# An attention and mixture kernel: TensorE's loop written out, two tiles moved in the sums, more output buffers, fewer row scores ahead

## The edit

TensorE's program of attention is written out for all 16 groups as ScalarE's is. In chunk 3, tile 11 goes from the DMA's list to GpSimd's, and tile 12 from GpSimd's to those that TensorE sums itself. There is an output buffer for each of the four chunks in place of two; with that, "Y" waits for an earlier GpSimd multiplication in place of an earlier store. In the first group 30 row scores are made ahead, the rest of the 84 among the tiles of its first three chunks, so that by chunk 3 as many are done as before.

```diff
-ADDS = [[0, 1, 2, 3], [0, 3, 5, 6, 7], [0, 3, 5, 6, 8, 9, 10, 11], [0, 3, 5, 6, 8, 10, 12]]
-DMA_ADDS = [[], [1, 2, 4], [1, 2, 4, 7], [1, 2, 4, 7, 9, 11]]
-REST = [[], [], [], [13, 14, 15]]
+ADDS = [[0, 1, 2, 3], [0, 3, 5, 6, 7], [0, 3, 5, 6, 8, 9, 10, 11], [0, 3, 5, 6, 8, 10, 11]]
+DMA_ADDS = [[], [1, 2, 4], [1, 2, 4, 7], [1, 2, 4, 7, 9]]
+REST = [[], [], [], [12, 13, 14, 15]]
...
+FIRST_DUE = [(0, 30), (T_OFF[1], 62), (T_OFF[2], 118), (T_OFF[3], rows_due(T_OFF[3]))]
+
+def rows_due_first(t):
+    for (t0, k0), (t1, k1) in zip(FIRST_DUE, FIRST_DUE[1:]):
+        if t0 <= t <= t1:
+            return k0 + (t - t0) * (k1 - k0) // (t1 - t0)
+
-def stage(c):
+def stage(c, due):
...
-        for k in range(rows_due(t), rows_due(t + 1)):
+        for k in range(due(t), due(t + 1)):
...
-STAGES = [stage(c) for c in range(CPB)]
+STAGES = [stage(c, rows_due) for c in range(CPB)]
+FIRST_STAGES = [stage(c, rows_due_first if c < CPB - 1 else rows_due) for c in range(CPB)]
...
-FIRST_ROWS = [k for k in range(LEAD) if ROWS[k] != ("M", CPB - 1)]
+FIRST_ROWS = [k for k in range(rows_due_first(0)) if ROWS[k] != ("M", CPB - 1)]
...
-        o_sb = [sb(f"o_sb{i}", [P, CH]) for i in range(2)]
+        o_sb = [sb(f"o_sb{i}", [P, CH]) for i in range(CPB)]
...
-        o_stored = [sem(f"a_o_stored{i}") for i in range(2)]
+        o_stored = [sem(f"a_o_stored{i}") for i in range(CPB)]
...
-            over_stages(pe, run)
+            over_stages_once(run)
...
                     elif kind == "Y":
-                        act.wait_ge(o_stored[cc % 2], n.lin(32, 16 * (cc // 2) + 16 - 32 * back))
+                        if cc >= 2 or not (first_group(n) or n.lin(1, -back) == 0):
+                            act.wait_ge(norm_ready, n.lin(CPB, cc - 1 - CPB * back))
                         nc.scalar.activation(l_sb[cc % 2][:, :], cols_ps[cols_slot(AT_Y[cc])][:, :], ACT.Copy) \
                             .then_inc(probs_ready, 1)
                     elif kind == "O":
-                        act.wait_ge(o_stored[cc % 2], n.lin(32, 16 * (cc // 2) + 16 - 32 * back))
+                        act.wait_ge(o_stored[cc], n.lin(16, 16 - 16 * back))
                         act.wait_ge(values_done, n.lin(NVG, J_OFF[cc + 1] // PER_VISIT - back * NVG))
-                        nc.scalar.activation(o_sb[cc % 2][:, :], o_ps[:, :], ACT.Copy).then_inc(chunk_copied, 1)
+                        nc.scalar.activation(o_sb[cc][:, :], o_ps[:, :], ACT.Copy).then_inc(chunk_copied, 1)
```

More of the change, by code:

```diff
@@ L717, in over_stages @@
             for c in range(PEEL):
-                run(Step(0, 0), c, [op for op in STAGES[c] if not of_group_before(op)])
+                run(Step(0, 0), c, [op for op in FIRST_STAGES[c] if not of_group_before(op)])
             with engine.Fori(0, NPAIR - 1) as pair:
@@ L738, in over_stages_once @@
                 for c in range(CPB):
-                    run(Step(g // 2, g % 2), c, [op for op in STAGES[c] if not (g == 0 and of_group_before(op))])
+                    run(Step(g // 2, g % 2), c, [op for op in (STAGES if g else FIRST_STAGES)[c]
+                                                   if not (g == 0 and of_group_before(op) or g == NG - 1 and of_group_after(op))])
             for c in range(PEEL):
@@ L873, in run @@
                             sp.dma_start(dst[bass.ds(n.lin(1, -back), 1), :, cc * CH:(cc + 1) * CH].squeeze(0),
-                                         o_sb[par][:, :]).then_inc(o_stored[par], 16)
+                                         o_sb[cc][:, :]).then_inc(o_stored[cc], 16)
             over_stages(sp, run)
-            for s in range(2):
-                sp.wait_ge(o_stored[s], 16 + 16 * (CPB * NG // 2))
+            for s in range(CPB):
+                sp.wait_ge(o_stored[s], 16 + 16 * NG)
             sp.wait_ge(gw_loaded, 16 * NW)
@@ L911, in run @@
                         wait_apart(pool, l_spread[cc % 2], n.lin(32 * NREP, 16 * NREP * (cc // 2 + 1) - 32 * NREP * back), passed_pool)
-                        nc.gpsimd.tensor_tensor(o_sb[cc % 2][:, :], o_sb[cc % 2][:, :], l_sb[cc % 2][:, :], ALU.mult) \
+                        nc.gpsimd.tensor_tensor(o_sb[cc][:, :], o_sb[cc][:, :], l_sb[cc % 2][:, :], ALU.mult) \
                             .then_inc(norm_ready, 1)
```

## The computation

```python
xn = layernorm(x)
q, k, v = xn @ wq, xn @ wk, xn @ wv          # 32, 8, 8 heads of 32
k, v = repeat(k, 4), repeat(v, 4)            # each key head serves 4 query heads
scores = einsum('bihd,bjhd->bhij', q, k) * SCALE
scores = where(causal, scores, finfo.min)
out = einsum('bhij,bjhd->bihd', softmax(scores), v).reshape(b, s, NH * HD)
s = out @ wo
p, i = top_k(softmax(xn @ W_router.T), 2)    # weights w of the experts, renormalised
h = einsum('td,erd->ter', xn, lora_A)
g = silu(xn @ W_base.T + b_base + einsum('ter,eor,te->to', h, lora_B, w) * 2.0)
return x + s * g
```

## Where the time went without the edit

| what | us |
|---|---|
| median of 3 runs | 3578.84 |
| lowest, highest | 3575.22, 3588.54 |
| profiled execution, its own time | 3588.89 |
| its span | 3587.1 |
| TensorE busy | 3328.6 (93%) |
| VectorE busy | 1889.7 (53%) |
| ScalarE busy | 1443.8 (40%) |
| GpSimd busy | 1371.6 (38%) |

### Its profile

How to read it: one execution, slowest core, us unless ns; L and a number is a source line. 1 busy time by engine, 2 the same in 40 slices (tenths; PEclk the granted TensorE clock), 3 DMA queues, 4 the chain that set the end, 5 groups by cost and what they waited for, 6 DMA issues and landing times. The chain is left out here.

```text
span 3587.1 us, 59110 instructions
## 1 busy us (share of the span) xinstructions
PE 3328.6 (93%) x17920; PEld 2219.9 (62%) x17920; DVE 1889.7 (53%) x4622; ACT 1443.8 (40%) x2658; POOL 1371.6 (38%) x565
## 2 busy tenths in 40 slices
PE   6999999799989988989999998999999699999999
PEld 5888888554545544544554554554554488877887
DVE  5333332676666666766766666676673222223333
ACT  3122121165655555655655555565565210100100
POOL 0000000075665665766766675676577100000000
PEclk9999999699999999999999999999999899999999
DMA  6555544356556556656656655655565454435554
GB/s 223 160 163 180 160 153 135 89 125 130 128 122 135 126 119 138 135 122 133 141 119 136 135 125 121 139 130 121 130 153 130 138 172 137 133 126 190 193 190 172
DMA packets 285847, 511.84 MB, mean 143 GB/s; under 512 B 41120, under 2 KB 156832, under 8 KB 263584
## 3 DMA queue, kind: packets, MB, share of 16 engines
q1 hardware_dynamic: 260256, 333.04, 31.5%
q0 software_dynamic: 23040, 167.78, 23.2%
q10 hardware_dynamic: 2304, 7.87, 0.6%
HBM read 205.03 MB, written 134.74 MB: 95 GB/s over the span
## 5 line engine op out<-in xcount | busy, mean ns | idle before, releaser
L890 POOL TENSOR_TENSOR added<-added,probs 128x2048 f32<-128x2048 f32 (+3 forms) x320 | 1182.5, 3695 | 806.8 <-PE o_ps L961 772.5
L1067 DVE TENSOR_REDUCE row_max<-rows_ps 128x1 f32<-128x512 f32 x1536 | 996.3, 683 | 417.6 <-PE rows_ps L923 415.9
L1043 ACT ACTIVATE probs<-cols_ps 128x512 f32<-128x512 f32 x1728 | 921.7, 609 | 324.1 <-PE cols_ps L1005 296.9
L1071 DVE CUSTOM_DVE_ANT_0 masked_rows<-rows_ps,tri 128x128 bf16<-128x128 f32 (+3 forms) x1024 | 485.0, 482 | 228.3 <-PE rows_ps L923 225.3
L1005 PE MATMUL cols_ps<-q_st,k_st 97*128 97x512 f32 x1248 | 530.3, 432 | 54.7 <-ACT dma_added L1043 54.1
L923 PE MATMUL rows_ps<-k_st,q_st 96*128 96x512 f32 (+3 forms) x1536 | 536.5, 382 | 24.7 <-DMA q_st<-scratch_q_hi 16.9
L961 PE MATMUL o_ps<-probs,v_st 128*32 128x512 f32 (+3 forms) x4224 | 434.1, 528 | 0.0
L1005 PE MATMUL cols_ps<-q_st_last,k_st 97*128 97x512 f32 x928 | 388.7, 433 | 34.5 <-issue 30.3
L1005 PEld LDWEIGHTS cols_ps<-q_st,k_st 97*128 97x128 f32 x1248 | 242.0, 194 | 225.6 <-issue 106.9
L923 PE MATMUL rows_ps<-k_st,q_st_last 96*128 96x512 f32 (+3 forms) x1024 | 373.8, 390 | 1.9
L923 PEld LDWEIGHTS rows_ps<-k_st,q_st 96*128 96x128 f32 x1536 | 302.5, 198 | 116.9 <-DVE row_max L1067 49.2
(11 more groups left out here) (113 smaller groups left out, 3912.3 us busy)
## 6 DMA issues: line engine op xcount, KB each, us to landing
dma_added<-probs POOLq DMA_DIRECT2D x160, 1024.0 KB, 7.7
q_st<-scratch_q_hi SPq DMA_DIRECT2D x96, 256.0 KB, 6.9
x_sb<-in_x SPq DMA_DIRECT2D x32, 512.0 KB, 4.0
scratch_xt_hi<-xt_hi SPq DMA_DIRECT2D x32, 512.0 KB, 6.1
scratch_xt_lo<-xt_lo SPq DMA_DIRECT2D x32, 512.0 KB, 6.8
scratch_q_hi<-out_hi SPq DMA_DIRECT2D x64, 256.0 KB, 2.4
scratch_q_lo<-out_lo SPq DMA_DIRECT2D x64, 256.0 KB, 2.9
l_sb<-scratch_l_inv SPq DMA_DIRECT2D x256, 64.0 KB, 5.0
```

The lines of the kernel that those rows point to most:

```text
L890: nc.gpsimd.tensor_tensor(total[:, :, q0:CH], total[:, :, q0:CH], probs_of(c, j)[:, :, q0:CH], ALU.add).then_inc(pool_added, 1)
L1043: nc.scalar.activation(probs_of(c, j)[:, :, i * P:(i + 1) * P], cols_ps[cols_slot(AT_T[t])][:, :].rearrange("p (h q) -> p h q", h=NREP), A ...
L1067: nc.vector.tensor_reduce(into, bank[:, :], AX.X, ALU.max).then_inc(rows_free, 1)
L1071: nc.vector.tensor_tensor_reduce(masked_rows[rows_slot(k)][:, 0:keys], bank[:, 0:keys], tri[:, CH - keys:CH], 1.0, MASKED, ALU.add, ALU.ma ...
```

## Measured

New time over old: 0.9687, so faster.

The changed kernel takes 3468.22 us (median of 4 runs, 3466.9 to 3473.21) against 3580.36 us for the kernel before, run beside it: ratio 0.9687, 95% interval 0.9666 to 0.9708, so 112 us less. Forecast were 3409 us, 170 us less, in a range of 3360 to 3480 us: the measured time lies inside it, near its slow end.

A forecast was written before the change was run, and what follows sets the result against it. TensorE was taken to bound the kernel in attention. The terms, 30 + 53 + 50 + 58 + 8 - 10 = 189 us, less 19 us given back, left 170 us: 3409 us, between 3360 and 3480 us.

The forecast's parts named there:

- the three stops: TensorE in attention: loop's turns 30 us, output-buffer store 53 us, row sums of chunk 3 awaiting DMA additions 50 us, less.
- new waits behind the fixed latencies of denominators and additions: Attention: these latencies stay as TensorE speeds up, so some should surface as new waits; 19 us given back.
- the clock: Lower clock behind each of TensorE's 34 waits in attention: 1.7 us each, 58 us less.
- the tile that TensorE now sums: Attention: one more tile per group, four matmuls of 0.16 us in 16 groups, 10 us more.
- the shorter front of the first group: First group of attention: front shrinks by 54 row scores, 27 us, but most must still be made; 8 us less net.
- The way to a slower kernel: TensorE's written-out program, fetched throughout, stops 5 us at each of 64 chunks: 320 us more, 3729 us; slower: 0.04.

## Looking back

### Why the forecast had the direction and too large a size

The main cause of the 112 us: TensorE bounds attention (it is busy 92% of it before and 96% after), and three stops that came back in its groups went away: its loop's turn (30.3 us in six), the wait behind the store of an output buffer (57.2 us, 2.1 left) and the wait for the DMA additions of chunk 3 (55.6 us). That is 141 us; two other stops grew by 38 us, so TensorE's idle time in attention fell by 101.9 us net, and its busy time by 18.0 us. Each of the three parts that aim at a stop is worth something alone: with TensorE written out alone the kernel took 55 us less, with four output buffers alone 47 us, with the two tiles moved alone 50 us. The forecast was 170 us less; 3468 us lies in its range of 3360 to 3480 us. The misses are nearly all on one side, so the range held because it was wide enough and not because errors cancelled. Point by point:

- The forecast took 30 + 53 + 50 = 133 us for the three stops. It measured 141. Right.
- It gave back 19 us for new waits behind the fixed latencies of denominators and additions. It was 38 us: this term was mis-sized, and nearly half of it was not foreseen in kind. What was foreseen is about 20 us. GpSimd's additions of chunk 2 end late: the waits before the row sums rose from 9.9 to 26.0 us, and with one of those additions given to TensorE they fell to 3.2 us and the span by 17 us. That a multiplication waiting for the inverse denominators holds these additions up is read off the timeline, where GpSimd stood 5.84 us in front of it, and was not tested. And VectorE's wait for the regrouped denominators rose from 25.5 us in 14 times to 50.7 us in 25, of which 3.9 us reach TensorE. What was not foreseen is VectorE's own loop, which turns at the same place as TensorE's did and stands 4.2 to 7.0 us: TensorE waits 17.4 us at its six turns. With VectorE written out too, TensorE's waits for VectorE's masked row scores fell from 21.5 to 3.1 us and the kernel from 0.9687 to 0.96 of the time before.
- It took 58 us for the clock, 1.7 us at each of 34 stops. This was the largest miss. TensorE's busy time fell by 18.0 us net; the added tile cost 13.8 us (next point), so at most 32 us came from the clock. The granted clock over attention rose from 0.94 to 0.97, not to 1: behind the first group's front the clock record of the trace shows 36 stretches at 0.50 (1.2 GHz) before, 198 us in all, and 15 after, 89 us. That is at most 1.5 us for each of the 21 that went: the price of a stop was about right and the count was wrong, because new stops bring the low clock as the old ones did. Nine of the 15 lie behind stops for VectorE (six at its turns, three behind its wait for denominators), four behind stops of 2.9 to 4.3 us for GpSimd, and two in the last group behind waits under 0.5 us. With VectorE's loop written out too, TensorE's busy time in attention fell by another 18.6 us with the same matmuls.
- It took 10 us for the tile that TensorE now sums, four matmuls a group. The trace has eight records a group for it (18048 against 17920 in all), and the sum over `probs` takes 2.34 us in place of 1.48 at the full clock: 0.86 us in 16 groups, 13.8 us.
- It took 8 us for the shorter front of the first group. Nothing of it can be told from noise: 54 row scores fewer ahead let the first column score start 28 us sooner, but the same 467 matmuls and 260 operations of VectorE stand between the first row score and chunk 3, which starts 107.5 us behind it in both traces. That part alone gave a ratio of 0.9986 (0.9967 to 1.0006). Which engine sets the 107.5 us stays open: TensorE is busy 105.8 us of them before and 103.5 after, VectorE 92 in both.
- The way to a slower kernel was instruction fetch of a program that runs once. No trace of a written-out program shows it: TensorE's column scores have no "issue" wait left. What it had at the turns, 4.8 to 5.3 us, is in keeping with the Trainium skill, "Runtime: NRT & Kernel Launch", section "Instruction fetch mechanics": fetch runs ahead in sequence, and a taken branch out of the fetched window waits for a transfer. This case's traces agree: the stops were at turns only, and went with the loop. The instruction queue q8 moved 137 packets before and 113 after. In attention before, its transfers come 8 us or more apart, save at the six turns, where one starts 1.8 to 2.3 us into TensorE's stop and the next 3.1 to 3.7 us later; after, none come closer than 13 us.

With these sizes the sum is 141 - 38 + 32 - 14 + 0 = 121 us, against 119.8 us measured in attention's window. The 32 us are what is left of TensorE's busy time, so this sum checks the idle terms and not the clock's.

The parts alone add up to 157 us (55, 47, 50 and 5, each of the first three known to about 10), the whole to 112. Part of the overlap is seen: with TensorE written out alone the DMA additions' wait fell from 55.6 to 15.1 us, so that stop is counted in two parts. The stop follows an order of issue: where GpSimd's last addition was issued behind SyncE's loads of the next group's queries, TensorE stopped, and where it was issued ahead, it did not, in 60 of 60 groups of four traces; one addition took 13.6 us to land behind the first load and 9.2 us ahead of it. The Trainium skill, "Trainium Kernel Development and Optimization", section "Key Constraints", has it that DMAs from these queues run on the same 16 DMA engines and interleave, which agrees. That this order is the cause was not tested by moving the loads, and what brought the addition ahead stays open.

### What to carry to other kernels

Price a removed stop up to the next engine that is nearly late at the same place, and look at every engine's program for it: two loops that turn together hide each other, and the second one's stop shows only when the first is gone. Count clock losses by the stops that remain, not by those removed. Work moved away from the front of a stage need not gain anything if the same work has to be done before the same deadline; here it gained nothing that could be measured.

### What the runs showed of the hardware that was not expected

A loop's turn in a long program cost TensorE 4.8 to 6.6 us and VectorE 4.2 to 7.0 us in these traces. A transfer's place in the order among queues went with its time to land: an accumulating DMA of 1 MB took 13.6 us when it was issued 0.5 us behind the first of three loads of 256 KB, and 9.2 us when it was issued 1.1 us ahead of it.

In the kernel before, each of TensorE's stops of 3.2 us and more in its attention groups was followed by a granted clock of 0.50, for 2.6 to 6.9 us behind the end of the stop and 4.8 us on average. These windows lie right behind a stop of 3.53 us (stretch, length, TensorE busy, granted clock, DMA):

```profile
1272.00:1273.00 1.00, 0.95 (x2) 0.50 1.13 240
...
1276.00:1277.00 1.00, 1.00 (x8) 0.50 0.00 0
1277.00:1278.00 1.00, 1.00 (x10) 0.61 0.00 0
```

The length of a stop alone does not decide it. In the changed kernel the clock stayed at 1.00 behind a stop of 1.86 us for GpSimd (first line), but behind one of 1.01 us for VectorE, which ended at 1003.87 us, it fell 1.7 us later and stayed at 0.50 for 6.8 us:

```profile
905.70:906.70 1.00, 0.99 (x12) 1.00 0.00 0
1003.90:1005.60 1.70, 1.59 (x5) 1.00 0.80 159
1005.60:1012.40 6.80, 6.80 (x26) 0.50 0.76 157
```

And with only the four output buffers, a stop of 3.74 us was followed by no low clock at all.
